# The first projection as a guest inside the row scan, and a backward scan in place

**Profile.** How to read it: one execution, slowest core, us unless ns; L and a number is a source line. 1 busy time by engine, 2 the same in 40 slices (tenths; PEclk the granted TensorE clock), 3 DMA queues, 4 the chain that set the end, 5 groups by cost and what they waited for, 6 DMA issues and landing times. The chain is left out here.

```text
span 7968.8 us, 179308 instructions
## 1 busy us (share of the span) xinstructions
PE 5681.6 (71%) x70280; PEld 3731.4 (47%) x70280; DVE 6158.1 (77%) x2272; ACT 4584.0 (58%) x5963; POOL 3476.7 (44%) x1458
## 2 busy tenths in 40 slices
PE   9996666666666566666666679989984555555587
PEld 8884444444444344444444445568872222222243
DVE  2334999999999799999999943323338999999754
ACT  6775555555555455555555511137766666666566
POOL 1112988878788498788787800001110000000001
PEclk9997888888888788788888889999996777767788
DMA  2333333333333233333333345524343333333254
GB/s 87 116 111 84 53 52 54 52 54 51 53 52 53 40 53 52 53 53 53 53 53 52 52 136 172 169 75 111 104 107 57 55 56 54 56 56 54 63 123 102
DMA packets 1156776, 584.07 MB, mean 73 GB/s; under 512 B 932336, under 2 KB 1109824, under 8 KB 1146880
## 3 DMA queue, kind: packets, MB, share of 16 engines
q1 hardware_dynamic: 1156096, 574.29, 36.2%
HBM read 363.16 MB, written 211.17 MB: 72 GB/s over the span
## 5 line engine op out<-in xcount | busy, mean ns | idle before, releaser
L798 DVE TENSOR_TENSOR_SCAN col_state<-col_decay,col_drive 128x4704 f32<-128x4704 f32 x192 | 1914.1, 10045 | 37.4 <-ACT col_drive L713 34.2
L798 DVE TENSOR_TENSOR_SCAN row_state<-row_decay,row_drive 128x4704 f32<-128x4704 f32 x192 | 1914.3, 10046 | 35.9 <-ACT row_drive L713 34.4
L580 POOL TENSOR_TENSOR c_diag<-col_c_raw,col_mask 128x96 f32<-128x96 f32 x192 | 1570.2, 8208 | 397.5 <-PE col_p_y L623 295.2
L580 POOL TENSOR_TENSOR c_diag<-row_c_raw,row_mask 128x96 f32<-128x96 f32 x192 | 1591.8, 8321 | 332.3 <-PE row_p_y L623 272.7
L623 PE MATMUL row_p_y<-row_state,c_diag 128*32 128x96 f32 x18432 | 920.7, 353 | 585.5 <-DVE row_state L798 387.9
L623 PE MATMUL col_p_y<-col_state,c_diag 128*32 128x96 f32 x18432 | 920.9, 353 | 584.0 <-DVE col_state L798 398.9
L708 ACT ACTIVATE col_decay<-col_p_fill,col_neg_a 128x768 f32<-128x768 f32 x576 | 600.1, 1042 | 827.8 <-PE col_p_fill L604 473.4
L708 ACT ACTIVATE row_decay<-row_p_fill,row_neg_a 128x768 f32<-128x768 f32 x576 | 599.7, 1041 | 828.0 <-PE row_p_fill L604 467.0
L774 DVE TENSOR_TENSOR_SCAN seq_inputs<-seq_decay,seq_inputs 128x1568 f32<-128x1568 f32 x288 | 984.4, 3419 | 3.2
L623 PEld LDWEIGHTS col_p_y<-col_state,c_diag 128*32 128x32 f32 x18432 | 648.4, 135 | 708.3 <-DVE col_state L798 396.8
L623 PEld LDWEIGHTS row_p_y<-row_state,c_diag 128*32 128x32 f32 x18432 | 644.4, 134 | 712.7 <-DVE row_state L798 388.3
(11 more groups left out here) (125 smaller groups left out, 7150.7 us busy)
## 6 DMA issues: line engine op xcount, KB each, us to landing
u_rows<-rec_dram SPq DMA_DIRECT2D x1152, 72.0 KB
merge_y_in<-y_dram SPq DMA_DIRECT2D x48, 1152.0 KB, 5.6
rec_dram<-p_rec SPq DMA_DIRECT2D x48, 972.0 KB, 4.3
dt_rows<-rec_dram SPq DMA_DIRECT2D x576, 72.0 KB
u_rows<-u_seq_dram SPq DMA_DIRECT2D x576, 72.0 KB
xact_dram<-p_x_cm SPq DMA_DIRECT2D x96, 288.0 KB, 3.1
y_dram<-row_y_sb SPq DMA_DIRECT2D x288, 96.0 KB, 2.2
y_dram<-col_y_sb SPq DMA_DIRECT2D x288, 96.0 KB, 2.2
```

What stands on the lines that cost most here:

```text
L580: c = pool.tensor_tensor(c_diag[k][:, j::4, j * SEQ:(j + 1) * SEQ], c_raw[k][:, j::4].unsqueeze(2).broadcast_to([128, STEPS // 4, SEQ]), m ...
L798: dve.tensor_tensor_scan(flat(state[d][:])[:, way], flat(decay[h][:])[:, way], flat(drive[h][:])[:, way], 0.0, ALU.mult, ALU.add).then_inc ...
```

**Timings so far.**

| | before |
|---|---|
| time, median of 3 runs | 7972.86 us (7968.67 to 7980.71) |
| the profiled execution | 7970.63 us, span 7968.8 us |
| granted TensorE clock, mean | 0.836 |
| PE busy | 5681.6 us (71%) |
| DVE busy | 6158.1 us (77%) |
| ACT busy | 4584.0 us (58%) |
| POOL busy | 3476.7 us (44%) |

**Task.**

```python
x_proj = x_flat @ W_in
x_ssm, x_gate = jnp.split(x_proj, 2, axis=-1)
x_2d = silu(conv3x3_depthwise(x_ssm) + conv_b)      # 192 channels
def sel(xs):
    return (xs @ W_sB, xs @ W_sC, jax.nn.softplus(xs @ W_sd + b_sd))
# along rows (1, 2) and along columns (3, 4), each forward and backward
h = exp(dt[:, :, None] * A) * h + dt[:, :, None] * Bt[:, None, :] * xt[:, :, None]
y = einsum('bdn,bn->bd', h, Ct)                      # 16 states, 48 steps
...
out = (concat([y1, y2, y3, y4]) @ W_merge + b_merge) * silu(x_gate) @ W_out
```

**Patch.** The first projection is no longer a stage of its own. A class `Projection` gives each engine pieces of it, and a new `bidir_block` calls them inside the row scan, between the twelve pieces of each half tile (`n` is the piece). The projection of a tile begins three tiles (six half tiles) ahead of its scan. It has single buffers and one tile of two PSUM banks, where before it had two or three buffers and eight banks. The fills of the scan use a ring of two banks in place of three; the six decay pieces come first, then the six drive pieces. The backward scan writes over its drive tile (`drive[h]`), and only the forward scan has a state tile (`ahead`). The copies of B within the record go from POOL to ACT. ACT copies the raw dt out of PSUM once more. The column scan uses the new block without a guest.

```diff
...
+    def __init__(self, nc, ctx, tag, x_pad, weights, consts, scratch, early):
...
+        self.xp = sb("xp", [CM, (SEQ + 2) * PADDED])
+        self.x_var = sb("x_var", [CM + 1, 3, (SEQ + 2) * WW])
+        self.x_tm = sb("x_tm", [128, SUBS, DI])
+        self.x_cm = sb("x_cm", [HD + 1, 2, CH])
+        self.mag = sb("mag", [128, SUBS, DI])
+        self.vals = sb("vals", [128, SUBS, REC])
+        self.rest = sb("rest", [128, SUBS, REC])
+        self.rec = sb("rec", [128, SUBS, RECORD], BF16)
+        self.c_rows = sb("c_rows", [NS, CH])
+        self.c_cols = sb("c_cols", [NS, CH])
+        self.bank = ctx.enter_context(nc.psum_tensor(f"{tag}_bank", [128, 2, 512], F32))
+        self.w_loaded = sem("w_loaded")
+        self.w_done = sem("w_done")
...
+    def sync_load(self, sp, g, k, b):
+        if since(g, 1):
+            sp.wait_ge(self.x_cut, g)
+        sp.dma_start(self.xp[:], self.x_pad[b, :, k * SEQ * PADDED:(k * SEQ + SEQ + 2) * PADDED]).then_inc(self.x_loaded, 16)
+    def sync_store_x(self, sp, g, k, b):
+        sp.wait_ge(self.x_cm_done, g + 1)
+        sp.dma_start(self.scratch["xact"][b, k].rearrange("h p t -> p h t"), self.x_cm[0:HD]).then_inc(self.x_stored, 16)
+        sp.wait_ge(self.c_copied, g + 1)
+        sp.dma_start(self.scratch["c_row"][b, k].rearrange("s n t -> n s t"),
+                     self.c_rows[:].rearrange("n (s t) -> n s t", s=SEQ)).then_inc(self.c_stored, 16)
+        sp.dma_start(self.scratch["c_col"][b, :, :, :, k * SEQ:(k + 1) * SEQ].rearrange("g s n r -> n (g s) r"),
+                     self.c_cols[:].rearrange("n (c r) -> n c r", r=SEQ)).then_inc(self.c_stored, 16)
+    def sync_store_rec(self, sp, g, k, b):
+        sp.wait_ge(self.c_stored, 32 * (g + 1))
+        sp.wait_ge(self.rec_done, g + 1)
+        sp.dma_start(self.scratch["rec"].rearrange("(b k s p) e -> b k p s e", b=IMAGES, k=CHUNKS, s=SUBS)[b, k], self.rec[:]).then_inc(self.rec_stored, 16)
...
+    def convolve(self, pe, sub, taps):
+        for tap in taps:
+            dy, dx = divmod(tap, 3)
+            rows = CM + 1 if tap == self.BIAS_TAP else CM
+            at = dy * WW + sub * 128
+            mm = pe.matmul(self.bank[:, sub // 2, sub % 2 * 256:sub % 2 * 256 + DI], self.x_var[0:rows, dx, at:at + 128],
+                           self.w_conv[0:rows, tap, :], start=(tap == 0), stop=(tap == TAPS - 1))
+        return mm
+    def tensor(self, pe, s, n):
+        cur = s.at(0)
+        if not cur:
+            return
+        S, place, trip = cur
+        g = 2 * trip + place // 2
+        if place % 2 == 0:
+            if n == 3:
+                pe.wait_ge(self.x_cut, g + 1)
+                if since(g, 1):
+                    pe.wait_ge(self.sel_copied, g)
+            if n in (3, 4, 5):
+                self.convolve(pe, 0, range(3 * (n - 3), 3 * (n - 2)))
+            if n in (9, 10, 11):
+                self.convolve(pe, 1, range(3 * (n - 9), 3 * (n - 8)))
+        else:
+            if n in (0, 1, 2):
+                mm = self.convolve(pe, 2, range(3 * n, 3 * n + 3))
+                if n == 2:
+                    mm.then_inc(self.conv_ready, 1)
+            if n == 5:
+                pe.wait_ge(self.silu_done, g + 1)
+                for sub in range(SUBS):
+                    for h in range(2):
+                        mm = pe.transpose(self.bank[0:HD, h, sub * 128:sub * 128 + 128], self.x_tm[:, sub, h * HD:(h + 1) * HD], self.ident[:])
+                mm.then_inc(self.tr_ready, 1)
+            if n == 8:
+                pe.wait_ge(self.x_cm_done, g + 1)
+                for h in range(2):
+                    mm = pe.matmul(self.bank[0:NS, 1, 0:CH], self.w_c[:, h, :], self.x_cm[0:HD, h, :], start=(h == 0), stop=(h == 1))
+                mm.then_inc(self.c_ready, 1)
+            if n in (8, 11):
+                if n == 11:
+                    pe.wait_ge(self.c_copied, g + 1)
+                for sub in (0, 1) if n == 8 else (2,):
+                    for h in range(2):
+                        rows = HD + 1 - h
+                        mm = pe.matmul(self.bank[:, sub // 2, sub % 2 * 256:sub % 2 * 256 + DI + NS], self.x_cm[0:rows, h, sub * 128:sub * 128 + 128],
+                                       self.w_sel[0:rows, h, :], start=(h == 0), stop=(h == 1))
+                if n == 11:
+                    mm.then_inc(self.sel_ready, 1)
+    def scalar(self, act, s, n):
+        wide = self.bank[:].rearrange("p b (a c) -> p (b a) c", a=2)[:, 0:SUBS, :]
+        cur, old = s.at(0), s.at(2)
+        if cur and cur[1] % 2 == 0 and n < 3:
+            g = 2 * cur[2] + cur[1] // 2
+            if n == 0:
+                act.wait_ge(self.x_loaded, 16 * (g + 1))
+                if since(g, 1):
+                    act.wait_ge(self.conv_ready, g)
+            a = act.activation(self.x_var[0:CM, n, :].rearrange("c (r w) -> c r w", w=WW),
+                               self.xp[:].rearrange("c (r w) -> c r w", w=PADDED)[:, :, n:n + WW], ACT.Copy)
+            if n == 2:
+                a.then_inc(self.x_cut, 1)
+        if cur and cur[1] % 2 == 1:
+            g = 2 * cur[2] + cur[1] // 2
+            if n == 3:
+                act.wait_ge(self.conv_ready, g + 1)
+                if since(g, 1):
+                    act.wait_ge(self.u_done, g)
+                act.activation(self.x_tm[:], wide[:, :, 0:DI], ACT.Silu).then_inc(self.silu_done, 1)
+                act.preload_act_table_set("natural_log_exp_and_others")
+            if n == 6:
+                act.wait_ge(self.tr_ready, g + 1)
+                if since(g, 1):
+                    act.wait_ge(self.x_stored, 16 * g)
+                    act.wait_ge(self.sel_ready, g)
+                act.activation(self.x_cm[0:HD], self.bank[0:HD, :, 0:CH], ACT.Copy).then_inc(self.x_cm_done, 1)
+            if n == 9:
+                act.wait_ge(self.c_ready, g + 1)
+                if since(g, 1):
+                    act.wait_ge(self.c_stored, 32 * g)
+                act.activation(self.c_rows[:], self.bank[0:NS, 1, 0:CH], ACT.Copy)
+                act.activation(self.c_cols[:].rearrange("p (c r) -> p r c", r=SEQ),
+                               self.bank[0:NS, 1, 0:CH].rearrange("p (r c) -> p r c", r=SEQ), ACT.Copy).then_inc(self.c_copied, 1)
+        if old and old[1] % 2 == 0:
+            g = 2 * old[2] + old[1] // 2
+            if n == 0:
+                act.wait_ge(self.sel_ready, g + 1)
+                if since(g, 1):
+                    act.wait_ge(self.rest_done, g)
+                act.activation(self.vals[:, :, 0:DI], wide[:, :, 0:DI], ACT.Copy).then_inc(self.sp_step, 1)
+                act.activation(self.vals[:, :, 2 * DI:], wide[:, :, DI:DI + NS], ACT.Copy).then_inc(self.sel_copied, 1)
+            if n == 1:
+                act.wait_ge(self.sp_step, 4 * g + 1)
+                if since(g, 1):
+                    act.wait_ge(self.dt_done, g)
+                act.activation(self.mag[:], self.vals[:, :, 0:DI], ACT.Abs).then_inc(self.sp_step, 1)
+                act.wait_ge(self.sp_step, 4 * g + 2)
+                act.activation(self.mag[:], self.mag[:], ACT.Exp, scale=-1.0).then_inc(self.sp_step, 1)
+            if n == 2:
+                act.wait_ge(self.sp_step, 4 * g + 3)
+                act.activation(self.mag[:], self.mag[:], ACT.Ln, bias=1.0).then_inc(self.sp_step, 1)
+            if n == 9:
+                act.wait_ge(self.u_done, g + 1)
+                if since(g, 1):
+                    act.wait_ge(self.rec_stored, 16 * g)
+                act.activation(self.rec[:, :, 0:REC], self.vals[:], ACT.Copy).then_inc(self.hi_done, 1)
+        if old and old[1] % 2 == 1:
+            g = 2 * old[2] + old[1] // 2
+            if n == 3:
+                act.wait_ge(self.rest_done, g + 1)
+                act.activation(self.rec[:, :, REC:2 * REC], self.rest[:], ACT.Copy).then_inc(self.mid_done, 1)
+            if n == 9:
+                act.wait_ge(self.lo_done, g + 1)
+                for q, n_q, p in B_COPIES:
+                    lo = PARTS * REC + q * NS
+                    a = act.activation(self.rec[:, :, lo:lo + n_q * NS].rearrange("p s (q n) -> p s q n", n=NS),
+                                       self.rec[:, :, p * REC + 2 * DI:(p + 1) * REC].unsqueeze(2).broadcast_to([128, SUBS, n_q, NS]), ACT.Copy)
+                a.then_inc(self.rec_done, 1)
...
+    def vector_before(self, dve, s):
+        old = s.at(2)
+        if old and old[1] % 2 == 0:
+            g = 2 * old[2] + old[1] // 2
+            dve.wait_ge(self.hi_done, g + 1)
+            if since(g, 1):
+                dve.wait_ge(self.lo_done, g)
+            dve.tensor_tensor(self.rest[:], self.vals[:], self.rec[:, :, 0:REC], ALU.subtract).then_inc(self.rest_done, 1)
+    def vector_between(self, dve, s):
+        cur, old = s.at(1), s.at(2)
+        if cur and cur[1] % 2 == 0:
+            g = 2 * cur[2] + cur[1] // 2
+            dve.wait_ge(self.sp_step, 4 * g + 4)
```

(243 more changed lines are left out.)

122 lines of the change are left out of this document (added).

**Predicted.** It took a serial PE and ACT chain of 47 to 49 us a tile, above DVE's 44.5 us, to bound the row scan: 2260 to 2350 us, with the start ending near 2430 us. It predicted 7700 us, range 7560 to 7880 us.

**Outcome.** The kernel needs nearly the same time, 0.2% more.

| | before | after |
|---|---|---|
| median | 7976.33 us (20 runs) | 7994.34 us (20 runs, 7982.15 to 8004.33) |
| ratio, 95% interval | | 1.002 (1.0013 to 1.0026) |
| profiled execution, span | 7968.8 us | 7998.5 us |
| first row scan starts | 750.2 us | 119.9 us |
| last row scan ends | 2666.1 us | 2696.2 us |

The kernel became 0.2% slower. The forecast was a gain of about 270 us. The head of 630 us is gone as planned, and the row stage became 660 us longer. Columns and all that follows are the same.

The account below looks back on a forecast made before the run.

Parts of the forecast that it names:

- The floor of DVE: Row scan with the projection merged in: 40.2 us of scans plus 4.3 us of added DVE operations, 44.5 us a tile.
- The start and the three leading tiles: Row stage outside the steady loop: some 140 us for the start, the three leading tiles and the drain.
- The second bank ring and the scan in place cost the column scan nothing: Column scan: keeps its 40.2 us a tile, since its second half has slack even with two banks.
- A serial chain of 47 to 49 us a tile: Row scan: PE and ACT work after the forward scan gives about 26 us odd, 22 us even half tiles; 2260 to 2350 us.
- The sums beside the chain: Row scan, work a tile: PE about 26 plus 13 us, ACT 23 plus some 13 us, each near 90% of 44.5 us.
- the end near 2430 us: Row stage: ends near 2430 us with the start, against near 2680 us before, a saving of about 270 us.
- The way to the other side: Row scan: PE's 0.82 clock and ACT's in-order waits make half tiles over 27 us, 54 us a tile, 8010 us; slower 0.05.

**Why the prediction was wrong.**

**The main cause.** The change takes 630 us of head away and makes the row scan stage 660 us longer. Of those, 194 us are the guest's own operations on DVE, and 478 us are new waits of DVE. About half of the waits have one cause, which is no engine's work: SP, the engine that issues the transfers, issues the stores of y behind the record store of the guest (the projection that is merged in), more than a tile after y is complete (62 us in the tile looked at); ACT's copy of the next y waits for them (144.5 us over the stage, 3.9 us in the tile shown); behind that copy, in program order, stand the inputs of the guest's convolution, so PE idles 5.4 us and works on at a lower clock; DVE then waits for the softplus and the record. With nothing but those six stores moved to the head of SP's step, the kernel took 7762.2 us in place of 7994.34 us, and DVE's waits fell from 477.7 to 252.0 us. The first tiles of the unmoved kernel, where the wait is not there yet, say the same: 49.8 us a tile against 54.6 us later.

**The floor of DVE: right.** I put it at two scans of 10.05 us a half tile plus 4.3 us of guest operations a tile, 44.5 us. The trace shows 39.8 us of scans (9.95 to 9.96 us each) and 4.3 us.

**The start and the three leading tiles: right.** I allowed 140 us for start, lead and drain, and the first row scan starts at 119.9 us.

**The second bank ring and the scan in place cost the column scan nothing: right.** It takes 1916.4 us against 1917.4 us.

**A serial chain of 47 to 49 us a tile: the step that failed.** I traced it through PE and ACT alone, by the three sums, the guest's products, the drive pieces and the copies, and got 22 us for the even and 26 us for the odd half tile, each up to the start of its own forward scan. Measured are 28.8 and 25.9 us, 54.6 us together. The even half, which I had put at DVE's floor, was 7 us too short: the forecast has no term for SP's program, so it put the transfers at nothing and did not ask behind which wait each one is issued. With the stores moved that half is 24.1 us (1431.13 to 1455.26), so about 5 of the 7 us are theirs. The period is then about 49.5 us, still somewhat over the chain that I gave, and the time 7762.2 us, inside the range of 7560 to 7880 us that I gave for the change as it was.

The odd half came within 0.1 us, and that was luck in part. I had a chain of some 15 us behind a scan and an inserted DVE operation (11.5 us together). In the trace PE starts the forward sums 3.1 us after the forward scan ends (1549.65 to 1552.72 us), and what holds it is a wait of 2.3 us for ACT, which has the two table loads around the SiLU (1.28 us each) between its decay pieces; from there to the next scan it is 12.8 us. The table loads were in no term of the forecast, though the projection has them before the change too. Without them in this half it takes 23.2 us, and PE starts the sums 0.7 us after the scan.

**The sums beside the chain.** I put PE at 39 us a tile, 13 us of them from the projection, where the granted clock was 1.00. In the tile shown (1510.91 to 1565.55 us) PE is busy 44.2 us: the convolution alone takes 13.6 us a tile (651.6 us over 48) where it took 9.0 us before (865.0 us over the 96 tiles of both projections). I put ACT's part of the projection at some 13 us, where the 380.20 us in the projection's window over some 36 tiles are 10.6 us; and 36 us are 81% of 44.5 us, not near 90%. ACT is busy 35.1 us in the tile shown. And the end near 2430 us is 250 us before 2680 us, where I wrote 270 us. The totals of PE and ACT were no terms of the 47 to 49 us themselves.

**The way to the other side** was named in the forecast: each half tile over 27 us, 54 us a tile, 8010 us, from PE's clock and ACT's waits in program order. It had 1 chance in 20. Period and time came close to it, in part by luck: only one half is over 27 us, at most 45 of the 48 tiles have that period (the last three have no guest and run at 40 us), and the wait that makes the difference is for a transfer. Its "waits in program order" hold. The clock was part of it (0.84 where moving the stores gives 0.89), but as a follower of the wait: nothing but the stores was moved. In the tile shown the granted clock is 1.00 when PE's idle 5.4 us begin (1516.25 to 1519.00 us), 0.50, the level of 1.2 GHz, behind them (1521.68 to 1528.50 us), where six matmuls of the convolution take 2.29 us, and 1.00, the level of 2.4 GHz, from 1530 to 1539 us, where they take 1.24 us. The Trainium skill, "TensorE: Matmul & The Clock Gate", Part 1, says that the throttled state is the default and activity releases it; the trace agrees in direction.

**What is left over the floor** of some 44 us, about 5 us a tile, is to one half the SiLU's table. With the stores moved, the SiLU left out and one table loaded once, the kernel took 7637.05 us, 125 us less than with the stores moved alone. In the kernel after, the load stands so between ACT's activations:

```profile
1545.97 1.05 ACT L944 ACTIVATE row_decay<-row_p_fill,row_neg_a 128x768 f32<-128x768 f32 x1 [0.44 <-PE row_p_fill L864]
1547.04 1.28 ACT L594 ACT_TABLE_LOAD   x1
1548.33 0.65 ACT L594 ACTIVATE row_p_x_tm<-row_p_bank 128x576 f32<-128x576 f32 x1
```

The Trainium skill, "ScalarE: Activation LUTs", What ACT_TABLE_LOAD costs, gives about 1283 ns for the load and some 1380 ns for a drain. The trace agrees with the first (1.28 us). Of the second nothing is seen here: the load starts 0.02 us after the decay piece ends, the SiLU 0.01 us after the load ends, and a pair of loads was worth 2.6 us. A further saving comes from PE: with a third of the convolution's taps, and the stores in their old place, the kernel took 7729.69 us. It overlaps with the others: with the stores moved and the SiLU a copy, the same cut took the time only from 7726.93 to 7643.8 us. ACT and PE, at 64% and 80%, are in series with DVE. That single buffers and a ring of two are the reason was not shown; no kernel with more buffers was run, so how much they would give back stays open.

**What to carry to other kernels.**

When work is merged into a running loop, draw the program of the engine that issues the transfers too. A store that nobody hurries for becomes a wait of the compute engines when it is issued behind a newly added wait, and its place in the queue must follow when its data is ready, not where the guest's code happened to fit. And where no engine is full but all of them wait, follow one wait back until it names something that is no engine; here that led from DVE to ACT, from ACT to a DMA, and from the DMA to its place in SP's program.

**What the runs showed that I had not expected.**

**POOL waits for a gap of DVE.** POOL's operation that builds c_diag takes 8.3 us before and 0.67 us after in the row stage, and still 8.1 us in the column scan. From the page of the kernel before, and of the kernel after:

```profile
L580 POOL TENSOR_TENSOR c_diag<-row_c_raw,row_mask 128x96 f32<-128x96 f32 x192 | 1591.8, 8321 | 332.3 <-PE row_p_y L623 272.7
```

```profile
L835 POOL TENSOR_TENSOR c_diag<-col_c_raw,col_mask 128x96 f32<-128x96 f32 x192 | 1555.1, 8128 | 413.3 <-PE col_p_y L884 333.2
...
L835 POOL TENSOR_TENSOR c_diag<-row_c_raw,row_mask 128x96 f32<-128x96 f32 x192 | 122.5, 669 | 2519.6 <-PE row_p_y L884 2432.5
```

In the row stage of the kernel after, its four operations of a tile run in 1.34 us at 1549.55, just as DVE stops to wait for the record's middle part (1.88 us). Where that wait is gone (the SiLU as a copy, stores in their old place) they take 3.15 us each, 12.26 us for the four of one tile (1477.83 to 1490.09), which end less than 1 us after DVE's scan ends at 1489.27. The Trainium skill, "GPSIMD Engine Reference", Specifications, says that its SBUF interfaces are shared with VectorE and that DVE instructions with two SBUF inputs contend for them; the scan is one of these, and the trace agrees. So POOL's 44% busy share before was mostly waiting, and its fall to 24% saved no time that DVE needed: with 0.67 us an operation the row stage is the longer one.

**Removing a function can move its table load.** With the SiLU and the load by hand gone there were still 48 + 47 loads in the stage, around Ln. One load by hand ahead of the stage, of a table with both Exp and Ln, took them all away, and with the stores moved the kernel went from 7726.93 to 7637.05 us.
